# Core attention's output projection in one FP32 product or in two FP32R products of split weights

## The chip, the cores and the metric

The kernel runs on one core of a Trainium2 chip. The time is that of the whole program on the device, in microseconds, from an execution that is timed as a whole; of several runs the median counts. A profiled execution beside them gives the trace: what each engine did and when. The engines are named as the trace names them: PE is TensorE's matmuls, PEld its weight loads, DVE VectorE, ACT ScalarE, POOL GpSimd, SP the engine that issues the DMA transfers.

## The reference

The program is a two-layer network on 64 sequences of 32 tokens of width 256: cross attention, a product attention and experts in layer 1, cross attention with a core attention, a difference attention and a Hadamard FFN in layer 2. The change concerns the core attention of layer 2, whose part of the reference is this (`_div_clamp_fp8` divides, clamps to +-448, rounds to BF16 and then to 8-bit floats):

```python
q = _fp8_linear_pertensor(ln_out, wq, wq_scale, q_in_scale).reshape(b, s, g, hpg, d)
q = _ln(q, qln_w, qln_b)
k = _fp8_linear_pertensor(ln_out, wk, wk_scale, k_in_scale).reshape(b, s, g, d)
k = _ln(k, kln_w, kln_b)
v = _fp8_linear_pertensor(ln_out, wv, wv_scale, v_in_scale).reshape(b, s, g, d)
core = _gqa(q, k, v).reshape(b, s, nh * d)
...
cat = jnp.concatenate([core, xout], axis=-1)
catq = _div_clamp_fp8(cat, proj_smooth)
return jnp.einsum('bsi,oi->bso', catq, wproj) * (proj_in_scale * proj_w_scale)
```

There are nh = 16 heads and g = 8 groups of keys and values, all of width d = 128. The output projection therefore multiplies heads that are rounded to 8-bit floats by the 2048 x 256 half of `wproj` that belongs to `core`.

## The kernel before

The program runs its parts one after another; each opens a block in which every engine has its own instruction stream, and semaphores order the streams. `core_attention` (line 1575) handles 16 tiles of 128 tokens (four sequences each). The order of each engine's work is written out by hand in a function `tile(i, h, cur, one, two)`, which at once works on three tiles: the attention of tile i, the projections of tile i + 1, the normalising and quantising of the tokens of tile i + 2, and, where h is given (h = i - 1), the output projection of tile h. `run` (line 1682) calls it first with no h, then in a loop of 13 turns, and then three times with less and less to do.

A turn of TensorE's `tile` is: scores of tile i (L1732); projections k = 0 to 5 of queries and keys of tile i + 1 (L1711); two token transposes (L1700); `project_out(h)` (L1752); the projections k = 6 and 7 of the values (L1711 too); `weigh_values`, which multiplies the probabilities by the values (L1744); 24 transposes of heads (L1723). `weigh_values` writes four banks of PSUM, one of which holds the output projection's result, so it first waits until VectorE has copied that result (`copy_output`, L2025, semaphore `y_copied`).

`project_out` waits for `oT`, the rounded heads, and does one FP32 matmul for each of the 16 heads, 128x128 by 128x256, that add up in one bank:

```python
for h in range(NH):
    m = pe.matmul(YB[:, 0:H], oT[:, h, :], wo[:, h, :], start=h == 0, stop=h == NH - 1)
```

The heads are rounded in two places. VectorE's `quantise_heads` (L2012 to L2021) scales the four banks into `qa` and forms `qb`, `qe` and the rounding constant `qm`. GpSimd adds `qm` to `qb` into `qa` (L1873) and takes it off again into `oT` (L1876). `qa` and `qm` are 128x2048 FP32, and nobody uses them until the first tile's `quantise_heads`.

VectorE's turn is: `shift_scores` (L1988, L1990), `copy_heads` k = 0 (L1977), `norm_probs` (L1995 to L2003), `copy_heads` 1 to 5 with the statistics of the next tokens between them, `norm_heads` (L1982), `quantise_tokens` (L1942 to L1968), in which `copy_output` stands just ahead of the last step, and `quantise_heads`.

Ahead of the loop VectorE prepares the weights, then both of the first two tiles' tokens (`all_tokens(0)`, `all_tokens(1)`), of which L1968 is the last step. TensorE projects tile 0, transposes its heads and the tokens of tile 1, waits for `late_weights` (the load of `wo`), and enters `run`.

Of the kernel before, what the change touches and what calls it, by code (L numbers as in the profile page):

```python
# [7 lines left out]
BF16 = mybir.dt.bfloat16  # L8
U16 = mybir.dt.uint16
U32 = mybir.dt.uint32  # L10
I32 = mybir.dt.int32
ALU = mybir.AluOpType
ACT = mybir.ActivationFunctionType
# [2 lines left out]
P = 128  # L16
H = 256
# [4 lines left out]
HD = 128  # L22
NH = 16
# [1364 lines left out]
def experts(nc, d, X, ident, tiles):  # L1388
# [6 lines left out]
    with Part(nc) as ctx:  # L1395
        def sb(name, shape, dt=F32):
            return ctx.enter_context(nc.sbuf_tensor(n + name, shape, dt))
# [17 lines left out]
        best = sb("best", [P, PT, 8])  # L1415
        at = sb("at", [P, PT, 8], U32)
        atf = sb("atf", [P, PT, 8])
# [157 lines left out]
def core_attention(nc, d, X, Yc, ident, tiles):  # L1575
# [6 lines left out]
    n = "c1_"  # L1582
# [4 lines left out]
    with Part(nc) as ctx:  # L1587
        def sb(name, shape, dt=F32):
            return ctx.enter_context(nc.sbuf_tensor(n + name, shape, dt))
# [3 lines left out]

        wqk = sb("wqk", [P, HC, NK * HD])
        wv = sb("wv", [P, HC, G * HD])
        wo = sb("wo", [P, NH, H])
        vecs = sb("vecs", [P, 20])
        smooth = sb("smooth", [P, NH])
        inv_in = sb("inv_in", [P, KINDS * HC])
# [5 lines left out]
        qa = sb("qa", [P, NH * P])  # L1605
        qb = sb("qb", [P, NH * P], BF16)
        qe = sb("qe", [P, NH * P], BF16)
        qm = sb("qm", [P, NH * P])
# [15 lines left out]
        sc = sb("sc", [P, NH, S])  # L1624
        pr = sb("pr", [P, NH, S])
        prT = sb("prT", [P, NH, S])
        oT = sb("oT", [P, NH, P])
        banks = [ctx.enter_context(nc.psum_tensor(f"{n}B{k}", [P, 512], F32)) for k in range(8)]
        ln = TokenNorm(ctx, nc, n, X, ident, pt=1)
        weights = ctx.semaphore(n + "weights")  # L1630
        head_weights = [ctx.semaphore(f"{n}head_weights{c}") for c in range(HC)]
        value_weights = ctx.semaphore(n + "value_weights")
        late_weights = ctx.semaphore(n + "late_weights")
        ready = ctx.semaphore(n + "constants_ready")
        setup = ctx.semaphore(n + "setup_steps")
        lstats = sig("ln2_stats", 1)
# [31 lines left out]
        @block.sync  # L1668
        def _(sp):
            sp.dma_start(vecs[:], d["vecs"]).then_inc(weights, 16)  # L1670
            sp.dma_start(smooth[:], d["smooth"]).then_inc(weights, 16)
            for c in range(HC):
                sp.dma_start(wqk[:, c, :], d["wqk"][c * P:(c + 1) * P, :]).then_inc(head_weights[c], 16)
            sp.dma_start(wv[:], d["wv"].rearrange("(c p) n -> p c n", p=P)).then_inc(value_weights, 16)
            sp.dma_start(wo[:], d["wo"].rearrange("(h p) n -> p h n", p=P)).then_inc(late_weights, 16)

        PB = [0, 1, 2, 0, 1, 2, 3, 0]
        TB = [1, 2, 0, 1, 2, 0]
        XB, YB, SB = banks[5], banks[6], banks[4]
        OB = banks[4:8]  # L1680

        def run(eng, tile):

            tile(0, None, True, True, True)
            with eng.Fori(0, tiles - 3) as h:
                tile(h + 1, h, True, True, True)
            tile(tiles - 2, tiles - 3, True, True, False)
            tile(tiles - 1, tiles - 2, True, False, False)
            tile(tiles, tiles - 1, False, False, False)

        @block.tensor
        def _(pe):
            for s in (xt_done, p_done, t_done, s_done, o_done, y_done):
                s.prime(pe)
            pe.wait_ge(ready, 1)

            def transpose_tokens(t):
                pe.wait_ge(xn_done.sem, xn_done.now(t, 1))
                for c in range(HC):
                    m = pe.transpose(XB[:, c * P:(c + 1) * P], ln.xn[:, 0, c * P:(c + 1) * P], ident[:])  # L1700
                m.then_inc(xt_done.sem, 1)

            def project(t, k):
                kind = (0, 0, 0, 0, 1, 1, 2, 2)[k]
                w = wqk[:, :, k * 512:(k + 1) * 512] if k < 6 else wv[:, :, (k - 6) * 512:(k - 5) * 512]
                if k == 0:
                    pe.wait_ge(xq_done.sem, xq_done.now(t, 1))
                if k in (3, 4, 5, 7):
                    pe.wait_ge(p_copied.sem, p_copied.now(t, {3: 1, 4: 2, 5: 3, 7: 4}[k]))
                for c in range(HC):  # L1710
                    m = pe.matmul(banks[PB[k]][:, :], xq[:, kind * HC + c, :], w[:, c, :], start=c == 0,  # L1711
                                  stop=c == HC - 1)
                m.then_inc(p_done.sem, 1)

            def transpose_heads(t, k):
                if k == 0:
                    pe.wait_ge(qn_done.sem, qn_done.now(t, 1))
                if k == 2:
                    pe.wait_ge(v_copied.sem, v_copied.now(t, 2))
                if k >= 3:  # L1720
                    pe.wait_ge(t_copied.sem, t_copied.now(t, k - 2))
                for h in range(4):
                    m = pe.transpose(banks[TB[k]][:, h * P:(h + 1) * P], qk[:, 4 * k + h, :], ident[:])  # L1723
                m.then_inc(t_done.sem, 1)

            def scores(t):
                pe.wait_ge(t_copied.sem, t_copied.now(t, 6))
                pe.wait_ge(oq_steps.sem, oq_steps.before(t, 1))
                for h in range(NH):
                    for b in range(BT):  # L1730
                        at = slice(b * S, (b + 1) * S)
                        m = pe.matmul(SB[at, h * S:(h + 1) * S], qkT[:, h, at], qkT[:, NH + h // 2, at],  # L1732
                                      start=True, stop=True)
                m.then_inc(s_done.sem, 1)

            def weigh_values(t, h):
                if h is not None:
                    pe.wait_ge(y_copied.sem, y_copied.now(h, 1))
                pe.wait_ge(pT_done.sem, pT_done.now(t, 1))
                pe.wait_ge(v_copied.sem, v_copied.now(t, 2))  # L1740
                for g in range(G):
                    for b in range(BT):
                        at = slice(b * S, (b + 1) * S)
                        m = pe.matmul(OB[b][:, g * 2 * S:(g + 1) * 2 * S], vn[at, g, :],  # L1744
                                      prT[at, 2 * g:2 * g + 2, :].rearrange("p h q -> p (h q)"),
                                      start=True, stop=True)
                m.then_inc(o_done.sem, 1)

            def project_out(t):
                pe.wait_ge(o_copied.sem, o_copied.now(t, 1))  # L1750
                for h in range(NH):
                    m = pe.matmul(YB[:, 0:H], oT[:, h, :], wo[:, h, :], start=h == 0, stop=h == NH - 1)  # L1752
                m.then_inc(y_done.sem, 1)

            def tile(i, h, cur, one, two):
                if cur:
                    scores(i)
                for k in range(6 if one else 0):
                    project(i + 1, k)
                if two:  # L1760
                    transpose_tokens(i + 2)
                if h is not None:
                    project_out(h)
                for k in range(6, 8 if one else 6):
                    project(i + 1, k)
                if two:
                    pe.wait_ge(xt_copied.sem, xt_copied.now(i + 2, 1))
                if cur:
                    weigh_values(i, h)
                for k in range(6 if one else 0):  # L1770
                    transpose_heads(i + 1, k)

            transpose_tokens(0)
            for k in range(8):
                if k == 6:
                    pe.wait_ge(value_weights, 16)
                project(0, k)
            for k in range(6):
                transpose_heads(0, k)
            transpose_tokens(1)  # L1780
            pe.wait_ge(late_weights, 16)
            run(pe, tile)

        @block.scalar
# [98 lines left out]
        def _(dve):  # L1883
# [28 lines left out]
            def token_stats(t):  # L1912

                Xt = X[:, t, :]
                dve.bn_stats(ln.stats[:, 0, :], Xt).then_inc(ln.summed.sem, 1)
                dve.wait_ge(ln.summed.sem, ln.summed.now(t, 1))
                dve.sem_inc(gate, 1)
                dve.bn_aggr(ln.mv[:, 0, :], ln.stats[:, 0, :]).then_inc(ln.aggregated.sem, 1)
# [14 lines left out]
            def norm_tokens(t):  # L1933
                dve.wait_ge(lr_done.sem, lr_done.now(t, 1))
                dve.tensor_scalar(ln.xn[:, 0, :], ln.xn[:, 0, :], ln.mv[:, 0, 0:1], ln.lr[:], ALU.subtract, ALU.mult
                                  ).then_inc(xn_done.sem, 1)
# [120 lines left out]
            def all_tokens(t):  # L2057
                token_stats(t)
                token_stats_again(t)
                norm_tokens(t)  # L2060
                quantise_tokens(t)

            all_tokens(0)
            for k in range(6):
                copy_heads(0, k)
            norm_heads(0)
            all_tokens(1)
            run(dve, tile)


# [657 lines left out]
```

## Time and profile before

| What | Value |
|---|---|
| Median of 3 runs | 4377.0 us (4372.99 to 4379.25) |
| Profiled execution, as timed | 4376.91 us |
| Its span, first to last instruction | 4375.1 us |
| PE busy | 3906.8 us (89%) |
| DVE busy | 2551.3 us (58%) |
| ACT busy | 1863.2 us (43%) |
| POOL busy | 216.3 us (5%) |
| Mean granted clock of TensorE | 0.941 |

Busy time is a sum over parts with different limits; what a change in one part is worth is read from that part. Core attention lies from about 1655 to 2320 us of the span. In a timeline row the first number is the start, the second the length, and the bracket at the end tells how long the engine had been idle and whose work ended that. The granted clock is a share of full speed: 1.00 is 2.4 GHz and 0.50 is 1.2 GHz.

### The profile page before, as it was taken

What the parts mean: (1) busy time and instruction counts of PE and PEld (TensorE: products, weight loads), DVE (VectorE), ACT (ScalarE), POOL (GpSimd) and SP (SyncE); (2) the same over time, 40 slices, a digit from 0 to 9 for tenths busy, and PEclk for the clock granted to TensorE, in tenths of its full rate; (3) what the DMA queues carried; (4) which work ended last, traced back from release to release, by engine and by line L of the source; (5) the groups of instructions that cost most, each with busy time, mean ns of one, the idle gap of its engine ahead of it and who ended that gap; (6) DMA issues with size and microseconds to landing.
All of it is one profiled execution on the core that took longest, in us unless ns stands there. A gap on an engine that the chain in (4) does not pass through costs nothing. (4 is left out here: it accounts for less than half of the span.)

```text
span 4375.1 us, 84534 instructions
## 1 busy us (share of the span) xinstructions
PE 3906.8 (89%) x29984; PEld 2551.8 (58%) x29984; DVE 2551.3 (58%) x6013; ACT 1863.2 (43%) x5062; POOL 216.3 (5%) x164
## 2 busy tenths in 40 slices
PE   6999999999799985888874999999999999789798
PEld 3666666666433552555553666666666666579555
DVE  4565655555311445777764677776777667457521
ACT  4555555555365113344432444444444444223111
POOL 0000000000000000222220000000000000000000
PEclk9999999999899987899886999999999999888799
DMA  3100100101000001000002000000000000000000
GB/s 108 34 29 29 34 29 29 34 29 34 34 1 33 0 0 58 1 0 0 0 1 78 25 24 24 24 24 24 24 23 20 24 24 24 25 6 0 32 0 19
DMA packets 90644, 105.19 MB, mean 24 GB/s; under 512 B 6320, under 2 KB 85808, under 8 KB 89136
## 3 DMA queue, kind: packets, MB, share of 16 engines
q1 hardware_dynamic: 90544, 103.86, 7.4%
q8 instruction: 63, 1.03, 0.1%
q14 instruction: 37, 0.30, 0.0%
HBM read 101.74 MB, written 2.10 MB: 24 GB/s over the span
## 5 line engine op out<-in xcount | busy, mean ns | idle before, releaser
L345 PE MATMUL x_Kb<-x_cT,x_wk 128*128 128x257 f32 x3072 | 801.9, 385 | 34.4 <-ACT x_sq L591 32.6
L345 PEld LDWEIGHTS x_Kb<-x_cT,x_wk 128*128 128x128 f32 x3072 | 542.3, 191 | 194.0 <-issue 93.6
L382 PE MATMUL x_PC<-x_pT,x_cn 128*128 128x512 f32 x1024 | 476.5, 608 | 2.5 <-DVE x_oT L879 0.8
L611 ACT ACTIVATE x_pr<-x_pr,x_ntop 128x257 f32<-128x257 f32 x512 | 261.0, 510 | 327.4 <-DVE x_ntop L841 186.6
L861 DVE COPY x_pT<-x_PTb 128x384 f32<-128x384 f32 x512 | 283.8, 554 | 167.3 <-PE x_PTb L375 164.2
L591 ACT ACTIVATE x_sq<-x_Kb 128x257 f32<-128x257 f32 x512 | 195.3, 381 | 309.3 <-DVE x_kT L826 303.3
L382 PEld LDWEIGHTS x_PC<-x_pT,x_cn 128*128 128x128 f32 x1024 | 185.2, 191 | 241.9 <-issue 228.3
L826 DVE TENSOR_SCALAR x_kT<-x_Kb,x_vecs 128x257 f32<-128x257 f32 x512 | 247.1, 483 | 133.9 <-PE x_Kb L345 129.8
L364 PE MATMUL x_Sb<-x_kT,x_qT 128*32 128x257 f32 (+1 forms) x4096 | 275.5, 383 | 5.0 <-DVE x_pr L844 3.4
L617 ACT ACTIVATE x_pr<-x_pr,x_rps 128x257 f32<-128x257 f32 x512 | 241.8, 500 | 82.1 <-DVE x_rps L854 81.3
L329 PE MATMUL x_PC<-x_wq,x_xnT 128*128 128x512 f32 x512 | 241.8, 607 | 4.4 <-DVE x_xnT L800 3.9
L411 PE MATMUL x_PC<-x_wo,x_oT 128*128 128x256 f32 x1024 | 235.6, 384 | 6.1 <-DVE x_oT L920 5.3
L1711 PE MATMUL c_B<-c_wqk,c_xq 128*128 128x512 f32 x384 | 196.4, 668 | 43.6 <-DVE c_qk L1977 31.5
L869 DVE SCALAR_TENSOR_TENSOR x_pcT<-x_pT,x_cT,x_PC 128x512 f32<-128x512 f32 x256 | 190.5, 745 | 72.7 <-PE x_PC L382 69.0
L373 PE MATMUL x_PTb<-ident,x_pr 128*128 128x128 f32 x1024 | 205.8, 283 | 25.7 <-DVE x_pT L861 22.6
L411 PEld LDWEIGHTS x_PC<-x_wo,x_oT 128*128 128x128 f32 x1024 | 193.9, 192 | 38.5 <-issue 6.2
L373 PEld LDWEIGHTS x_PTb<-ident,x_pr 128*128 128x128 f32 x1024 | 115.7, 141 | 141.4 <-issue 119.3
L704 POOL COPY x_qT<-x_qTn 128x512 f32<-128x512 f32 x128 | 77.7, 651 | 2385.1 <-ACT x_qTn L582 1356.2
L364 PEld LDWEIGHTS x_Sb<-x_kT,x_qT 128*32 128x32 f32 x4096 | 125.8, 110 | 117.6 <-issue 45.9
L836 DVE CUSTOM_DVE_ANT_0 x_pr<-x_Sb,x_rs 128x257 f32<-128x257 f32 x256 | 108.8, 425 | 129.8 <-ACT x_rs L606 121.5
L595 ACT ACTIVATE x_kT<-x_Kb,x_bkv 128x257 f32<-128x257 f32 x256 | 121.9, 476 | 128.1 <-PE x_Kb L345 117.9
L1711 PEld LDWEIGHTS c_B<-c_wqk,c_xq 128*128 128x128 f32 x384 | 79.1, 212 | 147.8 <-issue 91.3
(285 smaller groups left out, 6537.9 us busy)
## 6 DMA issues: line engine op xcount, KB each, us to landing
x_cT<-in_ctxT SPq DMA_DIRECT2D x128, 257.0 KB, 2.8
x_cn<-in_ctx SPq DMA_DIRECT2D x128, 256.0 KB, 2.9
x_wq<-in_x_wq SPq DMA_DIRECT2D x2, 2048.0 KB, 7.6
x_wo<-in_x_wo SPq DMA_DIRECT2D x2, 2048.0 KB, 16.1
e_w<-in_e_w SPq DMA_DIRECT2D x3, 1152.0 KB, 7.7
c_wqk<-in_c_wqk SPq DMA_DIRECT2D x2, 1536.0 KB, 8.2
X<-in_x SPq DMA_DIRECT2D x1, 2048.0 KB, 8.1
c_wo<-in_c_wo SPq DMA_DIRECT2D x1, 2048.0 KB, 17.6
```

Source lines behind the costliest of these rows:

```text
L329: m = pe.matmul(QB[k][:, :], xnT[:, c, :], wq[:, c, k * 512:(k + 1) * 512], start=c == 0, stop=c == HC - 1)
L345: m = pe.matmul(Kb[j % 2][:, 0:SE], wk[:, c, g * HD:(g + 1) * HD], cT[:, b, c, :], start=c == 0, stop=c == HC - 1)
L364: m = pe.matmul(Sb[v % 2][a * S:(a + 1) * S, 0:KW], qT[:, b, J * g + j, :], kT[:, g, :], start=True, stop=True)
L373: pe.transpose(PTb[:, c * P:(c + 1) * P], pr[:, v, c * P:(c + 1) * P], ident[:])
L382: m = pe.matmul(PC[h][:, :], cn[:, b, c, h * P:(h + 1) * P], pT[:, c, :], start=c == 0, stop=c == KC - 1)
L411: m = pe.matmul(PC[1][:, 0:H], oT[:, h, :], wo[:, h, :], start=h == 0, stop=h == NH - 1)
L591: act.activation(sq[:, g, :], Kb[j % 2][:, 0:SE], ACT.Square).then_inc(k_sq.sem, 1)
L611: act.activation(pr[:, v, :], pr[:, v, :], ACT.Exp, bias=ntop[:, u:u + 1], scale=1.0 if L1 else -1.0, accum_out=ps[:, u:u + 1]).then_inc(e ...
L617: act.activation(pr[:, v, :], pr[:, v, :], ACT.Copy, scale=rps[:, u:u + 1]).then_inc(pn_done.sem, 1)
L826: dve.tensor_scalar(kT[:, g, 0:SE], Kb[j % 2][:, 0:SE], vecs[:, 8:9], None, ALU.mult).then_inc(k_raw.sem, 1)
L861: dve.tensor_copy(pT[:, :, v * P:(v + 1) * P], PTb[:, 0:(KC + 1) * P].rearrange("p (c r) -> p c r", r=P)).then_inc(pt_copied.sem, 1)
L1711: m = pe.matmul(banks[PB[k]][:, :], xq[:, kind * HC + c, :], w[:, c, :], start=c == 0, stop=c == HC - 1)
```

## The change

The output weights `wo` become two tensors of the type FP32R (a four-byte type of TensorE that keeps fewer bits of each number than FP32): `wo_upper`, the weights converted to it, and `wo_lower`, what the conversion left out. Both are exact, since the weights have few bits. `oT` gets the same type. `project_out` does two matmuls for each head, so 32 in place of 16, all into the same bank.

The weights are loaded in two halves into `qa` and `qm`, which are free at that time. VectorE splits them after `all_tokens(1)`, in four instructions, ahead of `run`. TensorE's wait ahead of `run` is now for these four steps (`halves`) in place of the load.

```diff
-        wo = sb("wo", [P, NH, H])
+        wo = [sb("wo_upper", [P, NH, H], F32R), sb("wo_lower", [P, NH, H], F32R)]
...
-        oT = sb("oT", [P, NH, P])
+        oT = sb("oT", [P, NH, P], F32R)
...
+        halves = ctx.semaphore(n + "weight_halves")
...
-            sp.dma_start(wo[:], d["wo"].rearrange("(h p) n -> p h n", p=P)).then_inc(late_weights, 16)
+            for stage, at in ((qa, 0), (qm, NH // 2)):
+                sp.dma_start(stage[:].rearrange("p (h n) -> p h n", n=H),
+                             d["wo"][at * HD:(at + NH // 2) * HD, :].rearrange("(h p) n -> p h n", p=P)
+                             ).then_inc(late_weights, 16)
...
             def project_out(t):
                 pe.wait_ge(o_copied.sem, o_copied.now(t, 1))
                 for h in range(NH):
-                    m = pe.matmul(YB[:, 0:H], oT[:, h, :], wo[:, h, :], start=h == 0, stop=h == NH - 1)
+                    for half in range(2):
+                        m = pe.matmul(YB[:, 0:H], oT[:, h, :], wo[half][:, h, :],
+                                      start=h == 0 and half == 0, stop=h == NH - 1 and half == 1)
                 m.then_inc(y_done.sem, 1)
...
             transpose_tokens(1)
-            pe.wait_ge(late_weights, 16)
+            pe.wait_ge(halves, 4)
             run(pe, tile)
...
+            def split_weights():
+
+                dve.wait_ge(late_weights, 16 * 2)
+                for j, stage in enumerate((qa, qm)):
+                    raw = stage[:].rearrange("p (h n) -> p h n", n=H)
+                    at = slice(j * NH // 2, (j + 1) * NH // 2)
+                    dve.tensor_copy(wo[0][:, at, :], raw).then_inc(halves, 1)
+                    dve.wait_ge(halves, 2 * j + 1)
+                    dve.tensor_tensor(wo[1][:, at, :], raw, wo[0][:, at, :], ALU.subtract).then_inc(halves, 1)
+                dve.wait_ge(halves, 4)
+
             all_tokens(0)
...
             all_tokens(1)
+            split_weights()
             run(dve, tile)
```

VectorE where the preparation of tile 1's tokens ends and the first turn begins, before (names are tensors with the prefix of the part, out<-in, and the semaphores waited for):

```order
L1963 TENSOR_TENSOR c_xa<-c_xa,c_xm 128x768 [waits c1_x_quantise_steps]
L1968 TENSOR_TENSOR c_xq<-c_xa,c_vecs 128x768 [waits c1_projected,c1_x_quantise_steps]
L1988 TENSOR_REDUCE c_ntop<-c_B 128x16 [waits c1_scores_done]
L1990 TENSOR_TENSOR c_sc<-c_B,c_ntop 128x512 [waits c1_softmax_steps]
L1977 TENSOR_SCALAR c_qk<-c_B,c_vecs 128x512 [waits c1_projected,c1_heads_transposed]
```

The same place of the changed kernel, whose lines are numbered seven higher here:

```order
L1970 TENSOR_TENSOR c_xa<-c_xa,c_xm 128x768 [waits c1_x_quantise_steps]
L1975 TENSOR_TENSOR c_xq<-c_xa,c_vecs 128x768 [waits c1_projected,c1_x_quantise_steps]
L2076 CAST c_wo_upper<-c_qa 128x2048 [waits c1_late_weights]
L2078 TENSOR_TENSOR c_wo_lower<-c_qa,c_wo_upper 128x2048 [waits c1_weight_halves]
L2076 CAST c_wo_upper<-c_qm 128x2048
L2078 TENSOR_TENSOR c_wo_lower<-c_qm,c_wo_upper 128x2048 [waits c1_weight_halves]
L1995 TENSOR_REDUCE c_ntop<-c_B 128x16 [waits c1_scores_done,c1_weight_halves]
L1997 TENSOR_TENSOR c_sc<-c_B,c_ntop 128x512 [waits c1_softmax_steps]
L1984 TENSOR_SCALAR c_qk<-c_B,c_vecs 128x512 [waits c1_projected,c1_heads_transposed]
```

Four instructions stand between the last step of the tokens and the first shift of scores.

TensorE at the same place, before (c_xn are normed tokens, c_qkT the transposed heads):

```order
L1700 MATMUL c_B<-ident,c_xn 128x128 [waits c1_xn_done]
L1700 MATMUL c_B<-ident,c_xn 128x128
L1732 MATMUL c_B<-c_qkT 32x32 [waits c1_out_quantise_steps,c1_heads_copied,c1_late_weights]
L1732 MATMUL c_B<-c_qkT 32x32 x63
L1711 MATMUL c_B<-c_wqk,c_xq 128x512 [waits c1_x_quantised]
```

and now:

```order
L1705 MATMUL c_B<-ident,c_xn 128x128 [waits c1_xn_done]
L1705 MATMUL c_B<-ident,c_xn 128x128
L1737 MATMUL c_B<-c_qkT 32x32 [waits c1_out_quantise_steps,c1_heads_copied,c1_weight_halves]
L1737 MATMUL c_B<-c_qkT 32x32 x63
L1716 MATMUL c_B<-c_wqk,c_xq 128x512 [waits c1_x_quantised]
```

The order is the same; the first scores' wait for the load has become one for the four steps on VectorE, and the first projections stand behind it.

## Rows read from the trace of the kernel before

**Rows 1.** The page: span of the profiled execution and number of instructions

```profile
span 4375.1 us, 84534 instructions
```

**Rows 2.** Timeline, TensorE, loop turns: start us, length us, work [idle before, releaser]

```profile
1752.97 1.94 PE L1732 MATMUL c_B<-c_qkT 128*32 128x32 f32 x128 [5.00 <-DVE c_qa L2012]
...
1805.33 7.07 PE L1752 MATMUL c_B<-c_wo,c_oT 128*128 128x256 f32 x32
1812.24 3.60 PE L1711 MATMUL c_B<-c_wv,c_xq 128*128 128x512 f32 x8
1817.65 3.27 PE L1744 MATMUL c_B<-c_prT,c_vn 32*128 32x64 f32 x64 [1.81 <-DVE Yc L2025]
...
1855.42 3.47 PE L1744 MATMUL c_B<-c_prT,c_vn 32*128 32x64 f32 x64 [1.84 <-DVE Yc L2025]
...
1893.35 2.01 PE L1744 MATMUL c_B<-c_prT,c_vn 32*128 32x64 f32 x64 [1.81 <-DVE Yc L2025]
...
1929.70 2.74 PE L1744 MATMUL c_B<-c_prT,c_vn 32*128 32x64 f32 x64 [1.68 <-DVE Yc L2025]
```

**Rows 3.** Timeline, VectorE and GpSimd, one loop turn

```profile
1816.83 0.48 DVE L2025 TENSOR_SCALAR Yc<-c_B,c_yscale 128x256 f32 x1
...
1820.97 2.48 DVE L2012 TENSOR_TENSOR c_qa<-c_B,c_inv_sm 128x512 f32<-128x512 f32 x4 [2.79 <-PE c_B L1744]
...
1826.78 4.11 POOL L1873 TENSOR_TENSOR c_qa<-c_qb,c_qm 128x2048 f32<-128x2048 bf16 x1 [28.95 <-DVE c_qm L2021]
1831.05 4.51 POOL L1876 TENSOR_TENSOR c_oT<-c_qa,c_qm 128x2048 f32<-128x2048 f32 x1 [0.16 <-POOL c_qa L1873]
1831.78 4.34 DVE L1999 TENSOR_TENSOR c_pr<-c_pr,c_rsum 128x512 f32<-128x512 f32 x1
```

**Rows 4.** Windows, TensorE, L1752 then L1744: stretch, length, busy (count), clock, DMA

```profile
1779.00:2231.00 452.00, 84.87 (x384) 0.90 0.00 0
1779.00:2231.00 452.00, 36.51 (x832) 0.90 0.00 0
```

**Rows 5.** Windows, TensorE: granted clock (PEclk) in four short stretches

```profile
1752.97:1754.80 1.83, 1.83 (x128) 0.50 0.00 0
1818.00:1820.50 2.50, 2.50 (x59) 0.53 0.00 0
1893.30:1895.30 2.00, 1.95 (x65) 1.00 0.00 0
2280.20:2285.70 5.50, 5.50 (x13) 0.50 0.00 0
```

**Rows 6.** Timeline, VectorE and TensorE, start of core attention

```profile
1724.26 0.96 DVE L1968 TENSOR_TENSOR c_xq<-c_xa,c_vecs 128x768 f32<-128x768 f32 x1
1725.27 12.61 PE L1711 MATMUL c_B<-c_wqk,c_xq 128*128 128x512 f32 x24 [5.11 <-DVE c_xq L1968]
1729.16 0.75 DVE L1977 TENSOR_SCALAR c_qk<-c_B,c_vecs 128x512 f32<-128x512 f32 x1 [2.62 <-PE c_B L1711]
```

**Rows 7.** Prices: groups by line (VectorE), then the timeline of TensorE in layer 1

```profile
L2016 DVE TENSOR_SCALAR c_qb<-c_qa 128x2048 bf16<-128x2048 f32 x16 | 19.6, 1227 | 0.6
L746 DVE TENSOR_TENSOR x_wk<-x_wk,x_wmean 128x2048 f32<-128x2048 f32 x1 | 2.3, 2293 | 0.0
...
405.06 1.95 PE L391 MATMUL x_PC<-x_pcT,x_wv 128*128 128x128 f32 x16
406.94 0.64 PE L353 MATMUL x_SSb<-x_sq,x_ones 128*32 128x257 f32 x8
```

**Rows 8.** Timeline, TensorE and VectorE, the last three turns

```profile
2252.77 7.07 PE L1752 MATMUL c_B<-c_wo,c_oT 128*128 128x256 f32 x32
2255.67 3.36 DVE L1982 TENSOR_TENSOR c_qk<-c_qk,c_rs 128x3072 f32<-128x3072 f32 x1 [1.95 <-ACT c_rs L1825]
2280.18 9.93 PE L1752 MATMUL c_B<-c_wo,c_oT 128*128 128x256 f32 x32 [8.27 <-POOL c_oT L1876]
2307.37 9.99 PE L1752 MATMUL c_B<-c_wo,c_oT 128*128 128x256 f32 x32 [14.67 <-POOL c_oT L1876]
```

More of the change, by code:

```diff
@@ L10 @@
 U32 = mybir.dt.uint32
+F32R = mybir.dt.float32r
 I32 = mybir.dt.int32
```

## The prediction

> **What bounds the kernel now.** The profiled execution took 4376.91 us, its span is 4375.1 [rows 1], so 1.8 us lie outside the span; the median of the three runs is 4377.0, 0.1 above, and I work from 4377. The change touches only core attention, so I read the timeline there, TensorE first, then VectorE and GpSimd, and the granted clock last.
>
> TensorE in one loop turn: output projection L1752, 7.07 us; values L1711, 3.60; then it idles 1.81 us for VectorE's copy of the last output (L2025) before weighing values, L1744 [rows 2]. From 1805.33 to 1812.24 the projection holds TensorE for 6.91 us. It is *not* what the wait ends on: L2025 stands in VectorE's order behind the quantising of the next tokens and starts at 1816.83, 4.4 us after the projection's end [rows 2, 3]. So in a loop turn the output projection has cover already.
>
> What is on the cycle: L1744 ends, VectorE quantises heads from L2012 to GpSimd's start, 5.8 us (1820.97 to 1826.78), GpSimd works to 1835.56, and only then does VectorE's L1999 end (4.34 us long, at 1836.12) [rows 3]; behind it come the copies, the squares, L1982, the tokens, L2025 and again L1744. The test: from one L1744 to the next it is 37.77 us where L1744 takes 3.27, and 36.35 where it takes 2.01 [rows 2]. Without L1744 that leaves 34.50 and 34.34. So **the length of L1744 adds one for one, that of L1752 not at all**.
>
> Why L1744 has two lengths shows in the granted clock: 0.53 on average in the long one at 1817.65 (mostly the 1.2 GHz level), 1.00 (2.4 GHz) in the short one at 1893.35 [rows 5]. Before each TensorE had idled 1.8 us. After an idle time of 5.00 us the scores at 1752.97 ran at 0.50 throughout [rows 2, 5].
>
> **The change, part by part.**
>
> *The projection itself.* 16 FP32 matmuls become 32 in FP32R of the same 256 columns. Before, each FP32 matmul is two records (384 in 12 turns, 84.87 us, so 7.07 a turn [rows 4]), 0.216 us apart (6.91/32), which at 2.4 GHz is 518 columns: two passes of 256 a record. No row shows FP32R. Lower bound: one pass of 256 columns, half a record, 0.108. Upper bound: as FP32, 0.432. Nearest row, since it streams 2 x 128 columns under one 128x128 weight load: L391, 16 records in 1.88 us from its start to the next group's (405.06 to 406.94), 0.1175 each [rows 7]. The halves exist because the format keeps few bits, which speaks for one pass; I take 0.1175: 32 x 0.1175 = 3.76, **3.15 us less** of TensorE a turn.
> The Trainium skill ("TensorE: Matmul & The Clock Gate", Back-to-back issue gap) gives 81 ns a matmul for a stream of loads and matmuls at 128 columns and 131 at 512; my estimate between them for 256 is 98 ns, 3.1 us a projection, and the sum below would be 1.9 us lower. The L391 row is slower than that rule, and I go by the row.
>
> *The 13 loop turns with a projection and tokens ahead.* The 3.15 us turn into waiting: TensorE's idle time before L1744 grows from 1.8 to about 4.95 us, and L2025 comes no earlier. What changes is the clock. With as much idle time as before the 1752.97 scores, I expect all 13 L1744 at 0.50 from the start. Price: the slowest seen is 3.47 [rows 2]; I take 3.45. Now the 13 sum to 36.51 us [rows 4]; then 13 x 3.45 = 44.85, **+8.3 us**, all on the cycle. Bounds: 0 (the clock goes on as it is) and +8.6 (3.47 each). The heads' transposes and scores may run slow too, but stand beside quantising and GpSimd: L1999 started 3.8 us before GpSimd's end (1831.78 against 1835.56) [rows 3], which covers at most 1.0 us of slower scores (half of the 1.94 at 1752.97) and 1.8 of a slower first projection (half of L1711's 3.60) [rows 2].
> The Trainium skill ("TensorE: Matmul & The Clock Gate", Why this matters for your kernels) asks for no idle gaps between bursts of matmuls, since the clock falls back; it speaks against this change, which widens a gap that another engine ends. The two clocks of rows 5 agree.
>
> *Splitting the weights.* Two loads into c_qa and c_qm in place of one into c_wo are hidden: nobody reads them until 1725. The split is four VectorE instructions of 128x2048 between L1968 and L1988. Subtraction: nearest is L746 of that size, 2.29 us. Conversion: none to this type is shown; L2016, to bf16, takes 1.23 (lower), the full two-operand rate 2.29 is the upper end; I take 1.23, nearest in kind. Sum 2 x (1.23 + 2.29) = 7.04, at most 9.2. VectorE starts it when L1968 ends, 1725.2 [rows 6]. Behind it wait the scores of tile 0 on TensorE (the new wait stands before them), hence L1988, and behind the scores TensorE's next projections, which now start at 1725.27. Scores had cover under quantising; now they follow the split at 1.94 us (half clock, the price of 1752.97 [rows 2]). Projections thus start at 1725.2 + 7.1 + 1.9 = 1734.2, **+9.0 us**. The first copy of heads (L1977 at 1729.16) waits for them already, 2.62 us [rows 6], so everything behind moves by that. Range 8.0 to 11.1: the scores at twice the clock take 1.0 less, the dearer conversion adds 2.1. If the scores had kept their cover, 7.1 would be left.
>
> *The last three turns.* Here the projection is on the path. At 2252.77 no tokens follow, L1744 came straight behind the values; L1982 starts at 2255.67 and with 3.36 us lets L2025 through at 2259.0, so nearly all of 3.15 is gained [rows 8]. The last two wait 8.27 and 14.67 us for GpSimd and take 9.93 and 9.99; at 2280.18, 5.5 us ran at half clock [rows 5, 8]. If as long stays cold: 5.5 us hold 23.4 of the 32 (256 columns at half clock, 0.235 by doubling 0.1175), the other 8.6 take 1.0; with 0.3 for the end of the last 6.8, 3.1 less each (2.3 to 4.3). The L1744 between may then start cold: +0.5 (0 to 1.5). Sum **-8.9 us**.
>
> *At nothing:* oT is written as FP32R by GpSimd in the same instruction (4.51 us [rows 3]); the extra semaphore; the twofold instructions in TensorE's queue.
>
> Sum: +8.3 + 9.0 - 8.9 = +8.4. Against it: cold turns leave TensorE less idle time before its fifth projection, so that now and then a slow stretch there goes; 1 us off, my choice. **4377 + 7.4 = 4384.4 us**, a loss of 0.17%. A measurement of this kernel can tell about 0.2%, 8.75 us, from no change, so this counts as the same, close to the edge.
>
> **Rivals.**
> 1. *FP32R runs at the FP32 rate*, so the format brings nothing: 32 x 0.432 = 13.8 us a projection. 6.9 more each: the last three +20.7, a loop turn 6.9 - 1.8 = 5.1, x 13 = +66, less 10.4 as L1744 gets warm (36.51 to 13 x 2.01), and +9.0: 4462 us, **slower**. It decides from about 0.216 a half: there the projection keeps its 6.9 us, nothing is gained at the end, the start stays, 4386, and above it the 1.8 us wait goes and each turn pays. Against: the halves would be pointless. For: no row shows the type.
> 2. *GpSimd writes FP32R more slowly.* L1876 is on the cycle: d us more costs about 15 d. From d = 0.1 on it is slower (4386). For: it is the one engine whose time differs by operand type here (4.11 against 4.51 [rows 3]); taking that 0.4 as d, 4390. Against: same width, same instruction.
> 3. *The clock goes on as now* in the loop: 4384.4 - 8.3 = 4376, no change. Against: idle time of 5 us has half clock behind it in rows 2 and 5.
> 4. *Gain*: halves at 0.108, a warm clock before every L1744 (2.01 x 13, -10.4 in place of +8.3): 4377 - 10.4 + 9.0 - 9.9 = 4366, faster. It needs the longer gap to leave the clock up.
>
> **How the numbers follow.** Forecast 0.70 (its own range 4379 to 4392), rival 1 0.06, rival 2 0.09, rival 3 0.11, rival 4 0.04. Of the forecast's 0.70 I put 0.40 below 4385.75 and 0.30 above, since the split's upper end alone adds 2. Same: 0.40 + 0.11 = 0.51; slower: 0.30 + 0.06 + 0.09 = 0.45; faster 0.04. The range takes in rival 3 and the small half of rival 2: 4375 to 4393.
>
> **What would show it.** FP32R records of the projection 0.1175 apart, a projection of some 3.8 us; TensorE's wait for L2025 some 5 us; L1744 at 3.4 us and granted clock 0.50 in all 13 turns, 37.9 us a turn; four VectorE steps of 7 us in all before the first scores, which start at 1732.4; last two projections under 7 us. Wrong would be: a shorter turn than 36.3 us, an L1876 other than 4.5 us, or a turn in which TensorE does not wait for L2025.

## The result and the profile after

| kernel | us, median (runs) | ratio to before, 95% interval |
|---|---|---|
| before | 4376.84 (20) | |
| after | 4387.11 (20) | 1.0022 [1.0015, 1.0029] |

The change costs 10.3 us, 0.22%. The interval goes from 6.6 to 12.7 us, so the sign is sure, the size less so. The profiled execution took 4386.21 us, and its span, on the page, is 9.3 us longer than in [rows 1]:

```profile
span 4384.4 us, 84541 instructions
```

The part that was changed can be cut out of the trace. Core attention starts with its first load, `c_vecs`, and the next part's first load, `x_wq`, follows its end. These are the rows of the two tensors by tile (count, shortest/median/longest ns, first and last start); the last start of `x_wq` is the one that counts:

```profile
L1672 SPq DMA_DIRECT2D c_vecs<-in_c_vecs x1: 340/340/340, 1657.6 to 1657.6; - x1
L280 SPq DMA_DIRECT2D x_wq<-in_x_wq x2: 368/370/372, 9.5 to 2331.6; - x2
```

The same two rows before:

```profile
L1670 SPq DMA_DIRECT2D c_vecs<-in_c_vecs x1: 340/340/340, 1655.2 to 1655.2; - x1
L279 SPq DMA_DIRECT2D x_wq<-in_x_wq x2: 368/370/373, 9.6 to 2321.9; - x2
```

That is 2331.6 - 1657.6 = 674.0 us; before it was 666.7 (1655.2 to 2321.9). **Core attention costs 7.3 us more**, by rows to two decimals 7.18. The other 2.1 us of the profiled pair lie ahead of it and behind it, in code that did not change. There the ten profiled executions of this study scatter: core attention starts between 1654.9 and 1657.8 us, and from its end to the span's end it is 2049.1 to 2059.8 us. So core attention's own length, not the span, is the sharper ruler for what follows. It is still one execution of each kernel, and in the kernel before the length of L1744 varies within the loop (2.01 to 3.47 us [rows 2]).

**One loop turn.** TensorE's timeline (start, length, work, idle before and its releaser):

```profile
1816.37 0.36 PE L1758 MATMUL c_B<-c_wo_upper,c_oT 128*128 128x256 f32 x1
1816.58 0.28 PE L1758 MATMUL c_B<-c_wo_lower,c_oT 128*128 128x256 f32 x1
...
1820.17 0.28 PE L1758 MATMUL c_B<-c_wo_lower,c_oT 128*128 128x256 f32 x1
1820.29 3.60 PE L1716 MATMUL c_B<-c_wv,c_xq 128*128 128x512 f32 x8
1828.61 3.69 PE L1749 MATMUL c_B<-c_prT,c_vn 32*128 32x64 f32 x64 [4.73 <-DVE Yc L2032]
```

The projection holds TensorE from 1816.37 to 1820.29, 3.92 us where it was 6.91. Its records stand 0.12 us apart (30 steps from 1816.58 to 1820.17). But weighing values, L1749, now waits 4.73 us instead of 1.81, and takes 3.69 us; in [rows 2] it took 2.01 to 3.47. Windows of TensorE (stretch, length, busy with count, granted clock, DMA): the projection, one L1749, and L1749 alone in the first 12 loop turns:

```profile
1816.37:1820.29 3.92, 3.92 (x35) 1.00 0.00 0
1828.70:1832.00 3.30, 3.30 (x64) 0.50 0.00 0
1790.00:2231.00 441.00, 44.15 (x768) 0.86 0.00 0
```

The projection runs at the full 2.4 GHz, L1749 at 1.2 GHz from its first matmul to its last. The 12 sum to 44.15 us: eleven at 3.69 and one at 3.55. VectorE and GpSimd in that turn:

```profile
1827.79 0.48 DVE L2032 TENSOR_SCALAR Yc<-c_B,c_yscale 128x256 f32 x1
...
1842.45 4.52 POOL L1883 TENSOR_TENSOR c_oT<-c_qa,c_qm 128x2048 fp32r<-128x2048 f32 x1 [0.16 <-POOL c_qa L1880]
1842.77 4.74 DVE L2006 TENSOR_TENSOR c_pr<-c_pr,c_rsum 128x512 f32<-128x512 f32 x1
```

L2032, the copy of the output that L1749 waits for, starts 7.5 us after the projection's end, so it is VectorE's order that holds it. GpSimd's step takes 4.52 us with an FP32R output, as in [rows 3] with FP32 (4.51). The turn is 38.0 us; without L1749 it is 34.3, as before.

**The start.** VectorE and TensorE in order of time:

```profile
1727.48 1.22 DVE L2076 CAST c_wo_upper<-c_qa 128x2048 fp32r<-128x2048 f32 x1
...
1732.20 2.29 DVE L2078 TENSOR_TENSOR c_wo_lower<-c_qm,c_wo_upper 128x2048 fp32r<-128x2048 f32 x1
1734.55 1.94 PE L1737 MATMUL c_B<-c_qkT 128*32 128x32 f32 x128 [13.90 <-DVE c_wo_lower L2078]
1736.41 11.69 PE L1716 MATMUL c_B<-c_wqk,c_xq 128*128 128x512 f32 x24
...
1739.63 0.75 DVE L1984 TENSOR_SCALAR c_qk<-c_B,c_vecs 128x512 f32<-128x512 f32 x1 [1.59 <-PE c_B L1716]
...
1741.30 0.69 DVE L2006 TENSOR_TENSOR c_pr<-c_pr,c_rsum 128x512 f32<-128x512 f32 x1
```

The four steps of the split take 7.0 us, the scores wait for the last of them and run 1.94 us, and the projections and the first copy of heads (L1984) follow. Counted from `c_vecs`, that copy comes 8.0 us later than before.

**The last turns.** TensorE's timeline:

```profile
2269.22 3.70 PE L1716 MATMUL c_B<-c_wqk,c_xq 128*128 128x512 f32 x8 [2.20 <-DVE c_qk L1984]
...
2280.11 2.01 PE L1749 MATMUL c_B<-c_prT,c_vn 32*128 32x64 f32 x64
...
2297.09 0.58 PE L1758 MATMUL c_B<-c_wo_upper,c_oT 128*128 128x256 f32 x1 [8.26 <-POOL c_oT L1883]
2297.47 0.42 PE L1758 MATMUL c_B<-c_wo_lower,c_oT 128*128 128x256 f32 x1
...
2301.53 0.41 PE L1758 MATMUL c_B<-c_wo_upper,c_oT 128*128 128x256 f32 x1
...
2303.87 2.01 PE L1749 MATMUL c_B<-c_prT,c_vn 32*128 32x64 f32 x64 [0.58 <-DVE Yc L2032]
```

From 2297.40 to 2301.50 the granted clock is 0.50, and the records stand 0.213 us apart (19 steps from 2297.47 to 2301.53). From the projection's start to L1749 it is 6.78 us (2297.09 to 2303.87) where before it was 10.51 (2280.18 to 2290.69).

The starts of weighing values divide core attention. These are the first and the 13th of the loop, after the change (TensorE's timeline; the two behind the loop are in the fence above):

```profile
1790.61 3.69 PE L1749 MATMUL c_B<-c_prT,c_vn 32*128 32x64 f32 x64 [4.74 <-DVE Yc L2032]
...
2248.90 3.69 PE L1749 MATMUL c_B<-c_prT,c_vn 32*128 32x64 f32 x64 [4.74 <-DVE Yc L2032]
```

and before, with the two behind the loop:

```profile
1780.01 3.18 PE L1744 MATMUL c_B<-c_prT,c_vn 32*128 32x64 f32 x64 [1.65 <-DVE Yc L2025]
...
2227.46 3.46 PE L1744 MATMUL c_B<-c_prT,c_vn 32*128 32x64 f32 x64 [1.82 <-DVE Yc L2025]
...
2263.20 2.01 PE L1744 MATMUL c_B<-c_prT,c_vn 32*128 32x64 f32 x64
...
2290.69 2.01 PE L1744 MATMUL c_B<-c_prT,c_vn 32*128 32x64 f32 x64 [0.58 <-DVE Yc L2025]
```

Core attention's 7.18 us thus split into +8.1 from `c_vecs` to the first of them, +10.8 over the next twelve turns (458.3 against 447.5 us), and -4.5, -3.7 and -3.5 in the last three.

### The profile page after: what moved, and what is told of

Read it like the earlier page. It is cut to its first block and busy times, and to the rows that moved or that the text cites. A ratio compares the mean times of both kernels' runs of the same rounds, so it can differ in the third digit from the quotient of the medians.

```text
span 4384.4 us, 84541 instructions
## 1 busy us (share of the span) xinstructions
PE 3867.0 (88%) x29984; PEld 2530.3 (58%) x29984; DVE 2558.1 (58%) x6017; ACT 1862.4 (42%) x5062; POOL 216.4 (5%) x164
## 5 line engine op out<-in xcount | busy, mean ns | idle before, releaser
L605 ACT ACTIVATE x_rs<-x_SSb,x_eps_h 128x257 f32<-128x257 f32 x192 | 91.0, 474 | 170.0 <-PE x_SSb L354 167.1
```

## The experiments

My theory: the shorter projection turns into a longer wait, the wait lowers TensorE's clock, and L1749 at the low clock is what the loop pays; the split costs its own time at the start; only the last turns gain. The table gives all eight kernels; the kernel before, run beside them, had medians of 4375.2 to 4375.4 us. Core attention is measured as above, in each one's profiled execution.

| kernel | us, median (runs) | ratio to before, 95% interval | core attention, us |
|---|---|---|---|
| before | | | 666.7 |
| after | 4387.11 (20) | 1.0022 [1.0015, 1.0029] | 674.0 |
| e1_early_copy | 4283.21 (4) | 0.9790 [0.9775, 0.9805] | 567.9 |
| e2_split_in_idle | 4377.31 (11) | 1.0008 [0.9999, 1.0017] | 667.0 |
| e3_fill_gap | 4359.06 (4) | 0.9959 [0.9944, 0.9974] | 653.2 |
| e4_split_alone | 4381.73 (11) | 1.0016 [1.0007, 1.0025] | 666.9 |
| e5_before_early_copy | 4305.11 (4) | 0.9839 [0.9824, 0.9854] | 588.5 |
| e6_upper_half | 4379.92 (11) | 1.0009 [1.0000, 1.0018] | 670.6 |
| e7_early_copy_and_split | 4276.10 (4) | 0.9775 [0.9760, 0.9790] | 558.4 |
| e8_before_gpsimd_halves | 4337.24 (4) | 0.9907 [0.9890, 0.9923] | 626.1 |

### The clock: fill the wait (e3)

The changed kernel, with matmuls that nobody reads in the wait before L1749:

```diff
                     project(i + 1, k)
+                if h is not None and two:
+                    for f in range(36):
+                        pe.matmul(OB[3][:, 0:H], oT[:, f % NH, :], wo[f % 2][:, f % NH, :], start=True, stop=True)
```

> The changed kernel with work added: in each of the 13 loop turns TensorE does 36 more FP32R matmuls of 256 columns (4.3 us) behind the values, into a bank that is overwritten right after. They fill the 4.74 us that TensorE waits. My theory: the turn grew because the clock falls in that wait, so with it filled weighing values takes 2.01 us and not 3.69, and the loop gets shorter by 13 x 1.68 = 21.8 us though TensorE does more: about 4365 us. Rival: the longer turn has another cause (the type, a bank, the order), and 4.3 us of more work costs nothing or more: 4387 to 4443.

Timeline of TensorE in a loop turn, the last of the added matmuls and L1749, then the window of L1749 alone:

```profile
1823.83 0.28 PE L1775 MATMUL c_B<-c_wo_lower,c_oT 128*128 128x256 f32 x1
1824.69 2.01 PE L1749 MATMUL c_B<-c_prT,c_vn 32*128 32x64 f32 x64 [0.58 <-DVE Yc L2035]
```

```profile
1779.00:2300.00 521.00, 30.20 (x960) 0.95 0.00 0
```

TensorE does 36 matmuls more in each of the 13 turns and the kernel is faster by 28 us than the change, by 0.41% than before. The wait is 0.58 us, and all 15 L1749 of the window take 2.01 us (30.20/15); the granted clock of the one shown is 1.00 (1824.70 to 1826.60). Core attention is 20.8 us shorter than after the change; 13 x (3.69 - 2.01) = 21.8. This is the theory's cause by itself: no work was taken away, only the idle time. The other 7 of the 28 us it does not explain; in the profiled pair, whose spans differ by 26.9 us, they lie in code that did not change. The Trainium skill ("TensorE: Matmul & The Clock Gate", Why this matters for your kernels) asks for no idle gaps between bursts of matmuls; the rows agree, 3.69 against 2.01 us.

### The start: split in VectorE's idle time (e2), split alone (e4)

e2 moves the two pairs of split instructions to places where VectorE waits anyway:

```diff
...
             all_tokens(0)
+            dve.wait_ge(late_weights, 16 * 2)
+            split_weights(0)
             for k in range(6):
                 copy_heads(0, k)
             norm_heads(0)
-            all_tokens(1)
-            split_weights()
+            token_stats(1)
+            split_weights(1)
+            token_stats_again(1)
+            norm_tokens(1)
+            quantise_tokens(1)
+            dve.wait_ge(halves, 4)
```

> The changed kernel with the split of the weights moved into two idle times of VectorE ahead of the loop: the first half behind the first tile's tokens (VectorE idle 3.96 us there, the half costs 3.5), the second behind the second tile's first statistics (idle 5.48 us). My theory: the split's 7.0 us and the scores behind it are all that the start costs, so the first copy of heads comes 8.0 us earlier: 4379 us. Rival: part of the start's 8 us is something else, the second weight load or TensorE's clock, and stays: 4383 or more.

Timeline of VectorE and TensorE:

```profile
1689.47 1.22 DVE L2074 CAST c_wo_upper<-c_qa 128x2048 fp32r<-128x2048 f32 x1
...
1709.51 1.20 DVE L2074 CAST c_wo_upper<-c_qm 128x2048 fp32r<-128x2048 f32 x1
...
1717.96 1.94 PE L1737 MATMUL c_B<-c_qkT 128*32 128x32 f32 x128
1725.02 12.60 PE L1716 MATMUL c_B<-c_wqk,c_xq 128*128 128x512 f32 x24 [5.11 <-DVE c_xq L1975]
```

The scores have their cover back (1717.96), the projections wait for the tokens (1725.02), as in [rows 6]. From `c_vecs` to the first L1749 of the loop it is 124.9 us, as before (124.8), where the change had 133.0. Core attention falls by 7.0 us to 667.0 (before 666.7), so the start's whole loss was the place of the split, not its amount. What is left of the change, the loop's loss and the gain of the last turns, comes to nothing within the interval.

e4 does the opposite: the split and its wait, but the FP32 product of before.

```diff
-        wo = [sb("wo_upper", [P, NH, H], F32R), sb("wo_lower", [P, NH, H], F32R)]
+        wo = [sb("wo_upper", [P, NH, H]), sb("wo_lower", [P, NH, H])]
...
-        oT = sb("oT", [P, NH, P], F32R)
+        oT = sb("oT", [P, NH, P])
...
-                    for half in range(2):
-                        m = pe.matmul(YB[:, 0:H], oT[:, h, :], wo[half][:, h, :],
-                                      start=h == 0 and half == 0, stop=h == NH - 1 and half == 1)
+                    m = pe.matmul(YB[:, 0:H], oT[:, h, :], wo[0][:, h, :], start=h == 0, stop=h == NH - 1)
```

> Only the start of the change: the weights come in two loads and go through the four VectorE instructions with TensorE waiting for them, but both tensors and oT are FP32 and the projection is 16 FP32 matmuls with the first of them, as before the change. My theory: the start costs 8 us and nothing else changes, the loop keeps its wait of 1.8 us and the last three turns their 7.07, 9.93 and 9.99 us: 4377 + 8 = 4385 us. Rival: the start is partly hidden in the first tile and the loss comes from the FP32R loop alone: 4379 or less.

One row of VectorE's timeline, and the window of L1749:

```profile
1725.18 1.22 DVE L2074 COPY c_wo_upper<-c_qa 128x2048 f32<-128x2048 f32 x1
```

```profile
1779.00:2300.00 521.00, 35.88 (x960) 0.92 0.00 0
```

The same window before, of L1744:

```profile
1779.00:2300.00 521.00, 40.54 (x960) 0.89 0.00 0
```

The split costs the same without FP32R (1.22 us a copy), and L1749 of tile 0 comes 8.0 us later than before, as expected. The whole was 3 us better than I wrote. In the profiled execution the clock in the loop happened to stay up more often: L1749 sums to 35.88 us where the kernel before has 40.54, with the same product and the same wait in the loop. Of another 3 us, 1.5 lie between the L1749 of the loop and 1.7 in the first of the last three turns, where the fifth projection took 3.70 us and not 5.40. With the wait at 1.8 us the clock hovers, and behind the start these two executions differ by 8 us. So e4 settles the start, and its total only within its interval of 3 to 11 us.

### The product: half of it (e6)

The changed kernel, multiplying with the upper halves alone:

```diff
-                    for half in range(2):
-                        m = pe.matmul(YB[:, 0:H], oT[:, h, :], wo[half][:, h, :],
-                                      start=h == 0 and half == 0, stop=h == NH - 1 and half == 1)
+                    m = pe.matmul(YB[:, 0:H], oT[:, h, :], wo[0][:, h, :], start=h == 0, stop=h == NH - 1)
```

> The changed kernel with the second matmul of each head left out (the lower halves of the weights are not multiplied, 16 FP32R matmuls a projection). Theory: in the loop the projection is off the cycle, TensorE only waits 1.9 us longer for the copy and weighing values stays at 3.69 us; the last three turns gain 1.9 us each and a little more at half clock: -6 to -9 against the changed kernel, 4379 to 4381 us. Rival: the projection counts in the loop too, and 13 x 1.9 us more go: some 4355 us.

Timeline of TensorE:

```profile
1866.77 3.69 PE L1749 MATMUL c_B<-c_prT,c_vn 32*128 32x64 f32 x64 [6.65 <-DVE Yc L2030]
...
1892.53 2.15 PE L1757 MATMUL c_B<-c_wo_upper,c_oT 128*128 128x256 f32 x16
```

The projection is down to 2.0 us and the wait up to 6.65; L1749 stays at 3.69 and the turn at 38.0 us. In the loop **the length of the product is worth next to nothing**: from the first to the 13th L1749 it is 1.3 us less than after the change, in one turn. The other 2 of the 3.4 us come behind that, in the last turns. The median fell by 7.2 us, as expected, but the 6 us or more that I expected of the last turns are not in the profiled execution: there the L1749 between the last two projections took 3.69 us where it had taken 2.01. In the reference's inputs these weights are rounded to 8-bit floats, so the upper halves may hold them whole and the lower ones add nothing; no run reads them out.

### What the loop is bound by: copy the output earlier (e1, e5)

L2032 stands in VectorE's order behind nearly all of the quantising of the tokens. Both kernels put it ahead of it, right behind the norm of the heads; e1 changes the kernel after, e5 the kernel before.

```diff
-            def quantise_tokens(t, h=None):
+            def quantise_tokens(t):
...
-                if h is not None:
-                    copy_output(h)
...
-                if two:
-                    quantise_tokens(i + 2, h)
-                elif h is not None:
+                if h is not None:
                     copy_output(h)
+                if two:
+                    quantise_tokens(i + 2)
```

> The changed kernel with one thing moved: VectorE copies the last output (L2025 before, L2032 after) right behind the normalising of heads (L1989) and not near the end of quantising tokens. My theory: in the loop TensorE waits 4.74 us for that copy only because of its place in VectorE's order. With it moved, TensorE goes from the values straight to weighing values, whose clock stays up: 2.01 us in place of 3.69; quantising of heads starts when VectorE is done with the tokens, some 3.1 us earlier, so a turn takes 34.9 us and not 38.0, and 13 turns save 40 us: about 4347 us. Rival: the turn is set by something else (the projection itself, or GpSimd's end with VectorE's work ahead of it), and the place of the copy changes nothing: 4387, or 4376 if only the clock is won.

Timeline of a loop turn, all three engines:

```profile
1963.91 0.48 DVE L2030 TENSOR_SCALAR Yc<-c_B,c_yscale 128x256 f32 x1
...
1965.55 2.01 PE L1749 MATMUL c_B<-c_prT,c_vn 32*128 32x64 f32 x64
...
1976.58 4.10 POOL L1880 TENSOR_TENSOR c_qa<-c_qb,c_qm 128x2048 f32<-128x2048 bf16 x1 [20.96 <-DVE c_qm L2026]
...
1979.53 1.70 DVE L2004 TENSOR_TENSOR c_pr<-c_pr,c_rsum 128x512 f32<-128x512 f32 x1
1980.83 4.78 POOL L1883 TENSOR_TENSOR c_oT<-c_qa,c_qm 128x2048 fp32r<-128x2048 f32 x1 [0.16 <-POOL c_qa L1880]
```

The direction was right and the size was far off: 4283 us instead of 4347. The turn fell from 38.0 to 30.0 us, where I had expected the wait and the low clock to go, and no more. L1749 indeed follows the values without a wait, at 2.01 us. But the same shift lets VectorE run on: it waits no more for L1749 (3.22 us) nor for the scores (1.09) and the projections (0.49), and the multiplication of the probabilities by their sums, L2004, takes 1.70 us instead of 4.74. The three waits stand in VectorE's timeline after the change, ahead of its 4.74 us:

```profile
1832.37 2.48 DVE L2019 TENSOR_TENSOR c_qa<-c_B,c_inv_sm 128x512 f32<-128x512 f32 x4 [3.22 <-PE c_B L1749]
...
1839.19 0.69 DVE L1995 TENSOR_REDUCE c_ntop<-c_B 128x16 f32<-128x512 f32 x1 [1.09 <-PE c_B L1737]
...
1841.11 0.75 DVE L1984 TENSOR_SCALAR c_qk<-c_B,c_vecs 128x512 f32<-128x512 f32 x1 [0.49 <-PE c_B L1716]
```

These four make 3.22 + 1.09 + 0.49 + 3.04 = 7.84 of the 8.0 us. The last one I had not foreseen; it is taken up in e8.

> The kernel before, FP32 projection and all, with VectorE's copy of the last output moved right behind the normalising of heads, as in e1, which took 104 us off the changed kernel where 40 were expected. Theory from the trace of e1: the copy's place lets weighing values, transposes and scores come earlier, so that VectorE starts the two-input multiply of norm_probs ahead of the short pause between GpSimd's two instructions and ends in it (1.70 us) and not behind GpSimd's second one (4.7 us). Here the FP32 projection ends 1.25 us after the heads are normalised, the copy waits that long, and L1988 comes 1.2 us earlier than before, which is just enough for the pause: a turn of about 31.4 us and not 37.2 on average, 13 turns, some 4301 us. Rival: the short projection is what makes the early copy pay, the FP32 one holds VectorE as long as it saves: 4370 to 4377 us.

Timeline of VectorE:

```profile
1996.94 0.48 DVE L2023 TENSOR_SCALAR Yc<-c_B,c_yscale 128x256 f32 x1 [1.42 <-PE c_B L1752]
...
2012.63 1.63 DVE L1997 TENSOR_TENSOR c_pr<-c_pr,c_rsum 128x512 f32<-128x512 f32 x1
```

With what e1 had shown, this came out as expected: 31.5 us a turn. The difference to e1 is the sentence above turned around. Once the copy no longer stands behind other work it waits 1.42 us for the FP32 projection itself: **now the product is on the path**, and the FP32R one is worth 1.5 us a turn. e1 is 21.9 us faster than e5.

### Both repairs (e7)

e1 and e2 together:

> The changed kernel with both moves, the early copy of e1 (4283 us) and the split in VectorE's idle times of e2. Theory: they touch different places, the loop and the start, and add: 4283 - 8 = 4275 us. Rival: with the start shorter another wait in the first tiles takes its place, 4281 us or more.

4276.10 us, as expected: 2.25% faster than before and 29.0 us faster than e5, which has the same order with the old product. The change's own idea is good for 0.7% of the time, in an order that lets it be.

### A multiplication that waits for GpSimd (e8)

In e1 L2004 ends 0.55 us after GpSimd's first instruction (1976.58 + 4.10 = 1980.68; 1979.53 + 1.70 = 1981.23). After the change it ended 0.54 us after the second (1842.45 + 4.52 = 1846.97; 1842.77 + 4.74 = 1847.51), before it 0.56 [rows 3]; in e5 it ended 0.55 after the first (2013.71; 2014.26). Where GpSimd does nothing, at 1741.30 of the kernel after, it takes 0.69 (the last row of the start, above). So it seems to do nothing while a GpSimd instruction runs. GpSimd's two instructions are the addition and the subtraction that round the heads (the expectation calls them multiplications). e8 tests it on the kernel before, with both cut into halves and nothing moved:

```diff
+                half = NH * P // 2
-                pool.tensor_tensor(qa[:], qb[:], qm[:], ALU.add).then_inc(oq_sum.sem, 1)
+                pool.tensor_tensor(qa[:, :half], qb[:, :half], qm[:, :half], ALU.add)
+                pool.tensor_tensor(qa[:, half:], qb[:, half:], qm[:, half:], ALU.add).then_inc(oq_sum.sem, 1)
...
+                flat = oT[:].rearrange("p h t -> p (h t)")
-                pool.tensor_tensor(oT[:].rearrange("p h t -> p (h t)"), qa[:], qm[:], ALU.subtract
+                pool.tensor_tensor(flat[:, :half], qa[:, :half], qm[:, :half], ALU.subtract)
+                pool.tensor_tensor(flat[:, half:], qa[:, half:], qm[:, half:], ALU.subtract
```

> The kernel before with one edit: each of GpSimd's two multiplications in the norm of the heads is cut into two of half the columns; VectorE's and TensorE's order is as before. Theory (VectorE's multiplication of the probabilities ends only in a pause between two of GpSimd's instructions, or behind the last of them): with three pauses a turn instead of one it ends about a pair of instructions earlier, some 2.1 us in each of the 13 turns of the loop, 4375 - 27 = 4348 us, with the multiplication nearer to 2 us than to 4.7. Rival (the pause came from the wait that stands ahead of GpSimd's second multiplication, and halves that wait for nothing leave none): the multiplication still takes 4 us or more and the time is 4375 us, or up to 0.5 us a turn more where the halves add a fixed cost each, 4382 us.

Timeline of VectorE, GpSimd and TensorE:

```profile
1827.67 2.35 POOL L1879 TENSOR_TENSOR c_oT<-c_qa,c_qm 128x1024 f32<-128x1024 f32 x1 [0.16 <-POOL c_qa L1875]
1827.86 2.71 DVE L2003 TENSOR_TENSOR c_pr<-c_pr,c_rsum 128x512 f32<-128x512 f32 x1
1829.97 2.81 POOL L1880 TENSOR_TENSOR c_oT<-c_qa,c_qm 128x1024 f32<-128x1024 f32 x1
...
1849.70 2.01 PE L1744 MATMUL c_B<-c_prT,c_vn 32*128 32x64 f32 x64 [1.68 <-DVE Yc L2029]
```

The multiplication starts beside the third instruction and ends 0.55 us after that one's end (1830.02; 1830.57), though the fourth waits for nothing: it gets in between two instructions that follow each other directly. The fourth pays with 2.81 us against 2.35. The turn loses 2.1 us, as expected, 27 us in 13 turns. The other 10 us were not expected: all L1744 of the loop now take 2.01 us (one 2.08), where the 13 in [rows 4] sum to 36.51, which is 13 x 0.8 more. The wait ahead of L1744 is 1.68 us, the same as ahead of the one of 2.74 us in [rows 2]; why the clock stays up here is open.

## Why the prediction was right, and where not

The forecast was 4384.4 us with a range of 4375 to 4393; the median is 4387.11, so what I had put just inside the bound of 0.2% came out just outside it. Its mechanism holds, its terms less well than the sum suggests.

| term | predicted, us | measured in core attention, us |
|---|---|---|
| start: split and uncovered scores | +9.0 | +8.1 |
| loop: L1749 at half clock | +8.3 | +10.8 |
| a slow stretch that goes | -1 | none in the loop; -1.9 in the first of the last three turns |
| last three turns | -8.9 | -9.9 beside that |
| sum | +7.4 | +7.2, with 0.1 from rounding |

- *FP32R's rate.* 0.1175 us a record forecast, 0.120 measured; 3.92 us a projection against 3.76. The nearest row was the right guide. The 98 ns that I estimated from the Trainium skill ("TensorE: Matmul & The Clock Gate", Back-to-back issue gap) are too few here; the measurement decides. Rival 1, the FP32 rate, is out. That the format keeps few bits, the other reason given, no run measured.
- *Nothing gained in the loop.* Right: the wait grew to 4.73 us, as forecast (4.95), the turn without L1749 kept its 34.3 us, and e6 shows that even half the product changes nothing there.
- *The clock.* Right in kind: twelve of the 13 L1749 of the loop take 3.69 us and one 3.55, and e3 shows that this is the price. Rivals 3 and 4, the clock as before or better, are out. **The mis-sized term is the length at half clock**: I took 3.45 us from the slowest one seen (3.47 in [rows 2]), but that one had begun faster, as the 0.53 in [rows 5] showed for its neighbour; at half clock throughout it takes 3.69. In the window that [rows 4] cover, 13 L1749 take 47.8 us against 36.5: +11.3. The 36.5 is one execution's: in e4, whose loop is that of before, the same window up to 2300 has 4.7 us less, so the term is sure only to some 5 us.
- *GpSimd.* Right: 4.52 us, rival 2 is out. So are the prices of the split: 1.22 and 2.29 us, taken as 1.23 and 2.29. One reason given for rival 2 was misread: GpSimd is not the one engine whose time differs by operand type, since VectorE's steps on 128x2048 in the trace before take 1.23 us from FP32 (L2016) and 0.69 from 16 bits (L2018).
- *The start.* Right in kind, 0.9 too dear. The split begins 0.2 us earlier than I put it, and the projections, which follow the scores now instead of an idle time, let the first copy through 3.2 us after their start instead of 3.9.
- *The last three turns.* The two cold projections gained 3.7 and 3.6 us, not 3.1: 22 and 24 records are slow, close to the 23.4 of the forecast, but they stand 0.213 us apart and not 0.235, so they take 4.9 and 5.3 us instead of 5.5, and the rest 1.3 and 1.1. The L1749 between them did not start cold (2.01 at 2303.87), so the +0.5 was not paid. In the first of the three, the fifth projection now runs at full clock (3.70 us at 2269.22; before 5.40).

So the terms missed by -0.9, +2.5 and -1.9, and cancelled: that their sum is right to 0.3 us is luck. The medians are 2.7 us above the forecast, and core attention explains 7.2 of their 10.3 us. The remaining 3 lie within the interval and the scatter of the unchanged parts; no run settles them.

What the prediction failed to look at is not in its sum: the 4.34 us of L1999 in [rows 3] stood there as a length, while it was a wait. Asking why a 128x512 multiplication takes six times as long as at another place (0.69 us) would have found 3 of the 8 us that e1 wins in each turn.

## What to carry to other kernels

Before making an operation faster, look whether the wait behind it ends on it, or on what stands ahead of its consumer in another engine's order; here one copy moved ahead turned the same product from a loss of 10 us into a gain of 22. A shorter operation on TensorE that only lengthens its wait can cost clock: take the price from an operation that ran at the low clock from end to end. And when the same instruction has two lengths in one trace, ask what the longer one holds: for L1749 it was the lower clock, for L1999 a wait for what ran beside it.

## What the runs showed of the hardware

- One FP32R matmul of 256 columns takes 0.120 us at full clock and 0.213 at half, in one record; an FP32 one of that size takes two records of 0.216 (6.91/32, [rows 2]). Two exact halves in FP32R are thus 1.8 times as fast as one product in FP32.
- VectorE and GpSimd write FP32R at the price of FP32: 1.22 us for a copy of 128x2048 in both types, 4.52 against 4.51 us for GpSimd's subtraction.
- A VectorE multiplication with both inputs in SBUF, 0.69 us by itself, stands still while a GpSimd instruction runs, and ends 0.53 to 0.56 us after that one's end in the loop turns of five kernels; the GpSimd instruction behind it gets 0.27 to 0.46 us longer. The Trainium skill ("SBUF — State Buffer", Who interferes with whom) describes it as a lock: a VectorE instruction with two inputs in SBUF and a GpSimd instruction that reads SBUF hold each other off for a whole instruction. These rows agree.
- More work made the kernel faster: 36 unused matmuls a turn shortened core attention by 20.8 us (e3).
